# The last rounds of a graph layer with residual and norm: another order of work on each engine, scales moved, extra transposes

**Profiler page.** One profiled execution on the slowest core, in us unless ns is written; L12 is line 12 of the kernel. 1 busy time (PEld: TensorE's weight loads), 2 busy tenths in 40 slices (PEclk: granted clock), 3 DMA queues, 4 the chain that ended last, 5 costly groups with the idle time before them and its releaser, 6 DMA issues.

```text
span 1677.0 us, 30184 instructions
## 1 busy us (share of the span) xinstructions
PE 1617.5 (96%) x7894; PEld 1322.4 (79%) x7894; DVE 1568.8 (94%) x4200; ACT 1251.8 (75%) x2071; POOL 1059.5 (63%) x1184
## 2 busy tenths in 40 slices
PE   5999999999999999999999999999999999999984
PEld 3788878878888888878887888888888878888863
DVE  7899999999999999999999999999999999999984
ACT  3687777777877778787787777878777787777852
POOL 0577677776777777776777777777767772223242
PEclk9999999999999999999999999999999999999987
DMA  3578878878888888888889888888888887778662
GB/s 129 157 237 257 247 221 265 264 239 266 255 269 255 247 249 260 255 255 273 249 241 285 254 250 253 256 264 259 254 262 258 256 253 259 269 250 269 233 216 72
DMA packets 147557, 409.14 MB, mean 244 GB/s; under 512 B 47601, under 2 KB 47979, under 8 KB 147382
## 3 DMA queue, kind: packets, MB, share of 16 engines
q1 hardware_dynamic: 99556, 311.65, 56.2%
q0 software_dynamic: 46768, 95.52, 22.5%
q10 hardware_dynamic: 1058, 0.01, 0.0%
HBM read 181.64 MB, written 231.22 MB: 246 GB/s over the span
## 4 chain that ended last, share of the span: by engine, by line
PE 85%; DVE 9%; ACT 3%; issue 3%; DMA 0%; POOLq 0%; DVEq 0%; SPq 0%; ACTq 0%
PE pR L1355 10%; PE pR L1358 10%; PE pR L1354 10%; PE pT L1426 10%; PE pL L1358 9%; PE pL L1355 9%; PE pL L1354 9%; PE pA L1354 5%; PE pA L1355 5%; PE pA L1358 5%; PE pA L1426 2%; DVE z_T_lo L754 2%; DVE y_rows L739 1%; DVE xst_bn L750 1%; DVE z_src L879 1%
## 5 line engine op out<-in xcount | busy, mean ns | idle before, releaser
L506 POOL DMA_INDIRECT dense_edges<-rec_stage x504 | 610.0, 1210 | 212.1 <-issue 143.1
L1169 ACT ACTIVATE z_rows<-x_rows,xst_rs_nm 128x511 f32<-128x511 f32 x392 | 296.8, 805 | 103.0 <-DVE xst_rs_nm L721 103.0
L1354 PE MATMUL pL<-ws_hi,z_T_hi 128*128 128x512 f32 x784 | 319.4, 407 | 4.7 <-DVE ws_lo L692 4.7
L1354 PE MATMUL pR<-ws_hi,z_T_hi 128*128 128x512 f32 x784 | 318.0, 406 | 0.0
L1355 PE MATMUL pL<-ws_lo,z_T_hi 128*128 128x512 f32 x784 | 312.0, 398 | 0.0
L1355 PE MATMUL pR<-ws_lo,z_T_hi 128*128 128x512 f32 x784 | 310.6, 396 | 0.0
L1169 ACT ACTIVATE out_rows<-y_rows,yst_rs_nm 128x512 f32<-128x512 f32 x392 | 297.0, 809 | 0.0
L745 DVE BATCH_NORM_STATS2 yst_bn<-y_rows 128x6 f32<-128x512 f32 x392 | 270.7, 691 | 6.8
L1185 ACT ACTIVATE z_T_hi<-pT 128x1024 fp32r<-128x1024 f32 x196 | 200.1, 1021 | 96.1 <-PE pT L1426 95.5
L750 DVE BATCH_NORM_STATS2 xst_bn<-x_rows 128x6 f32<-128x512 f32 x392 | 264.3, 674 | 1.1 <-issue 1.1
L754 DVE TENSOR_TENSOR z_T_lo<-pT,z_T_hi 128x1024 fp32r<-128x1024 f32 x196 | 237.6, 1212 | 13.2 <-ACT z_T_hi L1185 13.2
(11 more groups left out here) (174 smaller groups left out, 2800.8 us busy)
## 6 DMA issues: line engine op xcount, KB each, us to landing
pass_b_sums<-sums SPq DMA_DIRECT2D x196, 514.0 KB
x_rows<-in_x SPq DMA_DIRECT2D x196, 512.0 KB
result<-out_rows SPq DMA_DIRECT2D x196, 512.0 KB
dense_edges<-rec_stage POOLq DMA_INDIRECT x504
src_rows<-in_x,edge_idx POOLq DMA_INDIRECT x104, 6.0
dst_rows<-in_x,edge_idx POOLq DMA_INDIRECT x93, 4.6
dst_sums<-pass_b_sums,edge_idx POOLq DMA_INDIRECT x93, 5.4
result<-outa_rows,node_idx POOLq DMA_INDIRECT x93
```

Source lines behind the costliest of these rows:

```text
L506: pool.indirect_dma_start(out=dense[:, :], out_offset=bass.IndirectOffsetOnAxis(ap=STG[:, u, j, 3:4], axis=0), in_=STG[:, u, j, 0:3], in_o ...
L1169: return a.activation(to, rows, ACT.Identity, bias=st[4][:, slot, t:t + 1], scale=st[3][:, slot, t:t + 1])
L1354: m_.matmul(bank, chunk(hi, k), w_hi[:, k, :], start=start and k == K_ORDER[0], stop=False)
```

**Starting point.**

| What | Value |
| --- | --- |
| median of 3 runs | 1677.12 us (1675.52 to 1678.09) |
| the profiled execution: own time, span | 1678.85 us, 1677.0 us |
| PE, DVE, ACT, POOL busy, share of the span | 96%, 94%, 75%, 63% |
| PE busy, granted clock, 1560 to 1600 us | 39.98 of 40 us, 1.00 |
| PE busy, granted clock, 1615 to 1630 us | 10.28 of 15 us, 0.68 |
| PE busy, granted clock, 1660 to 1677 us | 2.73 of 17 us, 0.60 |
| starts of the totals (L898) of windows 87 to 92 | 1623.85, 1631.38, 1638.83, 1645.18, 1655.02, 1662.88 us |
| from one matmul of a window's product to the next | 0.43 us at 1635.2 to 1637.3 us, 0.23 us at 1642.0 to 1643.4 us |
| last scatter on POOL, end of the span | 1668.22, 1677.0 us |

**Computes.**

```python
def _L0_gnn_ref(node_feature, edge_index, W_l, b_l, W_r, gamma, beta):
    ...
    h = _layer_norm(node_feature, gamma, beta)
    src, dst = (edge_index[0], edge_index[1])
    summed = jax.ops.segment_sum(h[src], dst, num_segments=n)
    cnt = jax.ops.segment_sum(jnp.ones((src.shape[0],), h.dtype), dst, num_segments=n)
    mean = summed / jnp.maximum(cnt, 1.0)[:, None]
    out = mean @ W_l.T + b_l + h @ W_r.T
    out = jax.nn.relu(out)
    return out + residual
...
x = _layernorm(x + _L0_gnn_ref(x, edge_index, ...), axis=-1)
```

**Patch.**

- Windows whose edges become complete at the same place are ordered MANY, TWO, ONE instead of the reverse, so the last three are MANY, TWO, ONE.
- From round 99 on, index loads, gathers and outputs are issued one round earlier than before (round 99 does both lags).
- On VectorE, the difference of the selected window and the statistics of the gathered one stand ahead of the total of the window before. The scales of the gathered window and of the totalled one are computed at the end of the same round instead of at the start of the next. ScalarE's roots, source rows and output rows move with them.
- On TensorE, a round from 99 on puts 5 transposes of the identity (into a bank that is read by nobody) between the window's transposes and its product, and 6 behind the product.

```diff
@@ -108,7 +108,7 @@
                 rows = PER_BLOCK * blocks + MARGIN
                 found.append((blocks, kind, j, rows // GROUP if rows < N - GROUP else NG - 1))
         windows, q = [], GATHER - 1
-        for at, (blocks, kind, j, ready) in enumerate(sorted(found)):
+        for at, (blocks, kind, j, ready) in enumerate(sorted(found, key=lambda f: (f[0], -f[1], f[2]))):
             q += 1
             while (GROUP_ROUNDS[groups_for(blocks) - 1] >= q - GATHER + INDEX - 1
                    or first_step(q) < min(ready + 3, NG)):
@@ -295,6 +295,10 @@
         def window_of(q, lag):
             return BY_ROUND.get(q - lag, NO_WINDOW)
 
+        def lags_of(q, lag):
+
+            return (lag,) if q < TAIL else (lag, lag - 1) if q == TAIL else (lag - 1,)
+
         def columns_bank(w):
 
             return (PU if w.begins + GATHER < TAIL else PT[0])[:, 0:LANES]
@@ -421,8 +425,9 @@
 
             def one_round(q):
                 for h, s in enumerate(steps_of(q)):
-                    if h == 0 and window_of(q, INDEX).exists():
-                        a_load(window_of(q, INDEX))
+                    for lag in lags_of(q, INDEX) if h == 0 else ():
+                        if window_of(q, lag).exists():
+                            a_load(window_of(q, lag))
                     if s.plus(-1).exists():
                         b_store_sums(s.plus(-1))
                     if s.plus(5).exists():
@@ -550,14 +555,16 @@
                 first, second = steps_of(q)
                 if first.exists():
                     copied_stats(first)
-                if window_of(q, GATHER).exists():
-                    gather_window(window_of(q, GATHER))
+                for lag in lags_of(q, GATHER):
+                    if window_of(q, lag).exists():
+                        gather_window(window_of(q, lag))
                 if second.exists():
                     copied_stats(second)
                 if q in GROUP_ROUNDS:
                     scatter(GROUP_ROUNDS.index(q))
-                if window_of(q, OUT).exists():
-                    scatter_out(window_of(q, OUT))
+                for lag in lags_of(q, OUT):
+                    if window_of(q, lag).exists():
+                        scatter_out(window_of(q, lag))
 
             def fast():
                 for q in range(0, LAST):
@@ -914,12 +921,12 @@
             def one_round(q):
                 gathered, selecting, totalled, ending = (window_of(q, lag) for lag in (GATHER, SELECT, TOTAL, OUT))
 
-                def sources_scaled():
-                    if selecting.exists():
-                        scale_of(gs, selecting, a_sd, a_rs, a_nm, selecting.times(1, 1))
-                        if selecting.kind == TWO:
-                            scale_of(g2, selecting, a_sd2, a_rs2, a_nm2, selecting.nth + 1)
-                        source_bias(selecting)
+                def sources_scaled(w=selecting):
+                    if w.exists():
+                        scale_of(gs, w, a_sd, a_rs, a_nm, w.times(1, 1))
+                        if w.kind == TWO:
+                            scale_of(g2, w, a_sd2, a_rs2, a_nm2, w.nth + 1)
+                        source_bias(w)
 
                 def selected():
                     if ending.exists():
@@ -967,28 +974,34 @@
                         window_y_aggr(totalled)
 
                 if q >= TAIL:
-                    if ending.exists():
-                        scale_of(ya, ending, a_ysd, a_yrs, a_ynm, ending.times(1, 1))
-                    sources_scaled()
+                    if q == TAIL:
+                        if ending.exists():
+                            scale_of(ya, ending, a_ysd, a_yrs, a_ynm, ending.times(1, 1))
+                        sources_scaled(selecting)
                     if selecting.kind == MANY:
                         same_dst(selecting)
-                    total()
                     if selecting.kind == TWO:
                         second_source_added(selecting)
                     if selecting.exists():
                         minus_difference(selecting)
+                    if gathered.exists():
+                        source_stats(gathered)
+                    total()
+                    rectified_window()
+                    low_parts_of_window()
                     if selecting.kind == MANY:
                         counted(selecting)
-                    rectified_window()
+                    if totalled.exists():
+                        window_y_stats(totalled)
+                    if gathered.exists():
+                        source_aggr(gathered)
+                        indices(gathered)
                     counts_inverted()
                     if totalled.exists():
-                        window_y_stats(totalled)
                         window_y_aggr(totalled)
-                    low_parts_of_window()
-                    if gathered.exists():
-                        source_stats(gathered)
-                        indices(gathered)
-                        source_aggr(gathered)
+                    sources_scaled(gathered)
+                    if totalled.exists():
+                        scale_of(ya, totalled, a_ysd, a_yrs, a_ynm, totalled.times(1, 1))
                     return
                 first, second = steps_of(q)
                 if q == -1:
@@ -1240,22 +1253,22 @@
                              scale=ya[3][:, i:i + 1]).then_inc(a_out, 1)
 
             def one_round(q):
-                gathered, selecting, ending = (window_of(q, lag) for lag in (GATHER, SELECT, OUT))
+                gathered, selecting, totalled, ending = (window_of(q, lag) for lag in (GATHER, SELECT, TOTAL, OUT))
 
                 def nothing():
                     pass
 
-                def sources():
-                    if selecting.exists():
-                        source_rows(selecting)
-
-                def root_of_window():
-                    if ending.exists():
-                        window_root(ya, ending, eps4, a_yvar, a_ysd, ending.times(1, 1))
-
-                def out_of_window():
-                    if ending.exists():
-                        window_out(ending)
+                def sources(w=selecting):
+                    if w.exists():
+                        source_rows(w)
+
+                def root_of_window(w=ending):
+                    if w.exists():
+                        window_root(ya, w, eps4, a_yvar, a_ysd, w.times(1, 1))
+
+                def out_of_window(w=ending):
+                    if w.exists():
+                        window_out(w)
 
                 def high_part():
                     if 0 <= q < KC:
@@ -1267,20 +1280,26 @@
                     if gathered.kind == MANY:
                         dst_wide(gathered)
 
-                def root_of_sources():
-                    if selecting.kind == TWO:
-                        window_root(gs, selecting, eps_half, a_var, a_sd, selecting.times(1, 1), 4.0)
-                        window_root(g2, selecting, eps_half, a_var2, a_sd2, selecting.nth + 1, 4.0)
-                    elif selecting.exists():
-                        window_root(gs, selecting, eps1, a_var, a_sd, selecting.times(1, 1))
+                def root_of_sources(w=selecting):
+                    if w.kind == TWO:
+                        window_root(gs, w, eps_half, a_var, a_sd, w.times(1, 1), 4.0)
+                        window_root(g2, w, eps_half, a_var2, a_sd2, w.nth + 1, 4.0)
+                    elif w.exists():
+                        window_root(gs, w, eps1, a_var, a_sd, w.times(1, 1))
 
                 first, second = steps_of(q)
-                if q >= TAIL:
+                if q == TAIL:
                     root_of_window()
                     root_of_sources()
-                    step_b(first, nothing, sources, nothing, out_of_window, nothing)
+                    sources()
+                    step_b(first, nothing, nothing, nothing, out_of_window, nothing)
+                if q >= TAIL:
                     wide_dst()
                     high_part()
+                    root_of_sources(gathered)
+                    root_of_window(totalled)
+                    sources(gathered)
+                    out_of_window(totalled)
                     return
                 def three_high():
                     for k in range(1, KC):
@@ -1463,6 +1482,10 @@
                     for t in range(PAIR):
                         tile(t)
 
+            def kept_busy(times):
+                for _ in range(times):
+                    m_.transpose(PT[1][:, 0:LANES], ident[:, :], ident[:, :])
+
             def differences_transposed(w):
                 pe.wait_ge(a_diff, w.times(1, 1))
                 if w.plus(-1).exists():
@@ -1497,6 +1520,17 @@
 
             def one_round(q):
                 gathered, selecting = window_of(q, GATHER), window_of(q, SELECT)
+                if q >= TAIL:
+                    if selecting.exists():
+                        differences_transposed(selecting)
```

(12 more changed lines are left out.)

**Forecast.** Bound at the end: a VectorE and ScalarE loop of about 6.3 us, about 8 us preparing kind TWO. Window 88's total near 1631.4, four rounds of about 6.8 us, then 14.1 us: 1672.5 us, range 1669 to 1676.5.

**Outcome.** Run time stayed within half a per cent, down by 0.22%.

| | before | after |
| --- | --- | --- |
| median, 15 runs each | 1676.34 us (1675.52 to 1678.80) | 1673.54 us (1672.21 to 1674.60) |
| the profiled execution: own time, span | 1678.85, 1677.0 us | 1673.56, 1671.8 us |
| start of the last window's total | 1662.88 us | 1657.74 us |
| from there to the end of the span | 14.12 us | 14.06 us |

The ratio is 0.9978, with a 95% interval of 0.9972 to 0.9985. In two further comparisons on other occasions the kernel before had medians of 1677.89 and 1678.82 us; beside the second the kernel after, run again, had 1673.97 us (ratio 0.9973, 0.9962 to 0.9983). So the gain is 2.8 us by the first medians and 4.9 us by the later ones, and much of that difference lies in the kernel before, whose single times spread over 1674.1 to 1680.7 us.

A forecast was written before the change was run, and what follows sets the result against it.

The forecast's parts named there:

- this mechanism: VectorE, end of program: the total ahead of the difference (0.61 us) leaves the loop from total to total of 7.45 us.
- a loop of VectorE and ScalarE over the source rows: End of program: the difference waits for source rows, so VectorE and ScalarE form their own loop of about 6.3 us.
- The prediction's other picture: End of program: the difference can be ready while the product runs, whose 2.8 us at full clock stops counting.
- The place: The change acts only in the last 60 us or so; the 14.1 us behind the last total stay.
- The sum: From window 88's total: four rounds of about 6.8 us on average instead of 7.9, 4.6 us less.
- the chances: Whole kernel: 0.62 for faster by over 0.2%, 0.33 for within 0.2%, 0.05 for slower.
- the one that prepares the window with two sources: End of program, round preparing kind TWO: the VectorE and ScalarE loop takes about 8 us.
- The clock: TensorE, end: at half clock a round still takes some 7.7 us; extra transposes should keep most of the end at full.
- the first one or two at half and the rest at full: Products at the end: first one or two at half clock, since the fall precedes the changed rounds; most at full.
- The other side: End: clock stays at half, extra transposes delay each window's own, time about 1678 us; chance of slower 0.05.

**Why the prediction was right, and why in part by luck.**

**The main cause.** The gain comes from the difference standing ahead of the total. Before, an ordinary round of the end was a chain: product, total, difference, transposes, high part, next product; 2.84 us passed between the start of the total and the next product. With only that exchange of two instructions on VectorE the kernel took 1674.08 us, beside 1673.97 us for the whole change and 1678.82 us for the kernel before on the same chip. The next product then starts 1.10 to 2.07 us after the total, at a granted clock as low as before (0.76 against 0.75). The forecast of 1672.5 us (1669 to 1676.5) named this mechanism, and 1673.54 us lies 1 us beside it. That the exchange is enough is shown; that it is needed is not, as the identity transposes alone, in the old order, brought as much (1672.92 us, beside 1677.89 us). The exchange was not undone with the rest of the change kept.

What sets the pace of an ordinary round after the change was also foreseen: a loop of VectorE and ScalarE over the source rows, of about 6.3 us. It measured 6.02 us, and the difference of window 89 waited 0.63 us for ScalarE. The prediction's other picture, a difference ready while the product runs, did not come in the kernel after: there each product had ended before the next difference began, by 0.06 to 1.0 us.

**The place.** The prediction said that only the last 60 us change and that the 14.1 us behind the last total stay. Both held: the stretch from the difference of window 87 to the last total fell from 47.05 to 42.56 us, and 14.06 us follow it.

**The size.** The sum gave 4.6 us. The profiled executions show 4.5 us in the end of the program, the medians 2.8 us in the first comparison and 4.9 us in a later one. In the first, 2.8 us is 0.22%, with an interval from 0.15 to 0.28%, so it lies hardly beyond the 0.2% that the chances were divided by. The forecast also set out from 1677.12 us, the median of three runs, where fifteen gave 1676.34 us; so part of its closeness is chance. The total of the sum was near, its terms were not:

- Missed: GpSimd's gathers. The sum had about 6.3 us for an ordinary round and about 8 us for the one that prepares the window with two sources. That round took 9.84 us, of which VectorE spent 3.16 us waiting for the second gather; the round behind it, which still carries the scales and source rows of that window, took 7.47 us. GpSimd issued one gather or scatter about every 1.3 us, and two scatters and two gathers stood ahead of that one (1629.23, 1631.07, 1632.38, 1633.74, then 1635.06 us), where before the change one scatter and two gathers did; it landed 4.5 us after its start. With the scatters back at their old place, one of them behind these gathers, and the second gather put ahead of the destination gather, nothing else changed, the wait was gone and the kernel took 1670.88 us instead of 1673.97 us. The Trainium skill, page "PSUM — Partial Sum Buffer", section "Engine vs sequencer instructions", says that the queues of ScalarE, VectorE and GpSimd are strictly first in, first out; this trace agrees, as the five starts above are in program order and the second gather never passes a scatter that it does not depend on.
- Mis-sized the other way: the last two rounds. They took 5.38 and 4.68 us, not 6.3 us. There is less or nothing left to gather, count and scale for, which is likely why; in the last one VectorE waits 0.78 us for the product.

The two errors cancelled, which is luck: from the total of window 88 to that of 92 the sum had about 27 us, and 27.37 us were measured.

**The clock.** This step failed. The prediction made the clock the condition of the gain: at half clock a round would still come to 7.7 us, hardly less than before. The new order without any identity transposes took 1673.90 us, as fast as with them (ratio 0.9979 to the kernel before), at a granted clock of 0.80 instead of 0.88 over the end. Its first round, with a product at half clock, took 6.86 us. The size of this term was not wrong, as an estimated 1 us of the 7.7 us was for the transposes left out here; wrong was that the gain would hang on it. The price of that product fell into the wait for the gather, which was 1.73 us instead of 3.16 us (some 0.8 us of this difference because the gather landed sooner). With the gather out of the way too, and still no transposes, the kernel took 1671.93 us, 6.9 us less than before at a granted clock of 0.79. It also failed in detail: product 88 ran at full clock and product 90, behind the wait, started at half, where I expected the first one or two at half and the rest at full.

**What the transposes are worth.** It depends on what else binds. In the old order they alone brought the kernel to 1672.92 us from 1677.89 us, with the clock up from 0.75 to 0.88. There the product was on the path in four of five rounds: before the change VectorE waited 1.79, 1.86, 2.37 and 3.55 us for it, and not for that of window 90. One wholly at half clock takes 12 x 0.43, about 5.1 us, and one at full 12 x 0.23 = 2.8 us; the five together took 21.7 us before and 16.4 us with the transposes. In the new order they brought nothing that shows, and once the gather was out of the way at most about 1 us (1670.88 us against 1671.93 us). The Trainium skill, page "TensorE: Matmul & The Clock Gate", section "What's actually happening", says that the array is throttled by default and that activity releases it; the runs agree, as the clock rose with nothing added but 49 transposes whose result nobody reads.

**Why the halves don't add up.** Transposes alone bring about 5 us, the exchange alone about 4.7 us, both with the rest of the change between 2.8 and 4.9 us. Both shorten the same loop through TensorE. In the new order that loop lies below two others: VectorE and ScalarE need about 6 us from one difference to the next (6.02 us between those of windows 88 and 89), and GpSimd's row needs until 1639.6 us for the second gather. With the transposes alone it does not: VectorE still waited for the product in four of five rounds (1.24, 0.37, 0.92 and 2.19 us). So part of the sum was there to be had, and the change gave it back to its own wait for the gather: with the gather moved, the whole took 1670.88 us, 7.9 us less than before on the same chip, more than either half. The exchange and the transposes together, without the earlier gathers, were not run. The new order of the windows (1673.21 us with it undone) and the total ahead of the statistics (1673.67 us) moved neither, and changed nothing that shows.

**The other side.** The strongest way to a slower kernel was a clock that stays at half while the six transposes delay each window's own. It did not come: the six that follow a product had ended in every round before the next difference was done, and TensorE still idled 0.47 to 1.14 us before each window's own transposes.

Left open is in part why single times of the kernel before spread over 6.6 us and those of the kernels changed here over 2 to 3 us. In the kernel before they go with the clock: in the 34 executions of the two later comparisons the six with a mean granted clock of 0.987 or more took 1674.11 to 1676.29 us, the eleven with 0.984 or less 1677.89 to 1680.74 us. The ends of the traced executions run at a mix of the two levels. What makes one execution fall to the lower level more often than another stays open.

**What to carry to other kernels.**

When a pipeline drains, look at each round as a loop over engines and ask which instruction stands in it only because of the order of one engine's list; one exchange of two VectorE instructions was worth as much here as the whole rewrite of the end. Before shifting work a round earlier, count every queue that has to follow, the one of gathers and scatters too: the shift put a second scatter ahead of a gather that is now needed a round earlier, and with the order of the gathers unchanged that cost 3 us. Two changes that shorten the same loop can be worth little more together than the larger of them alone, once another loop binds, so try each alone.

**What the runs showed of the hardware.**

A higher clock came cheaply: 49 transposes of an identity, 11 to a round and 5 in the last, lifted the granted clock over 42 us of a draining pipeline from 0.75 to 0.88 in the old order of work and from 0.80 to 0.88 in the new one, and cost the work between them nothing that shows. And the same gather of 128 rows, with the same two scatters and two gathers ahead of it, took between 3.7 and 4.8 us from its issue to its landing in the five kernels that kept GpSimd's new row, a whole microsecond of spread in a transfer on which the round waits. What it depends on was not tested.
